# A scan-and-FFN pipeline on one core: the first two and the last two batches drawn together in the schedule

**Profiler page.** How to read it: one execution, slowest core, us unless ns; L and a number is a source line. 1 busy time by engine, 2 the same in 40 slices (tenths; PEclk the granted TensorE clock), 3 DMA queues, 4 the chain that set the end, 5 groups by cost and what they waited for, 6 DMA issues and landing times.

```text
span 4977.9 us, 50492 instructions
## 1 busy us (share of the span) xinstructions
PE 4094.9 (82%) x11584; PEld 1329.8 (27%) x11584; DVE 4264.4 (86%) x5503; ACT 3473.1 (70%) x5275; POOL 4291.9 (86%) x2281
## 2 busy tenths in 40 slices
PE   6867676898888888888888888888888888585878
PEld 2212121232222223222232223232222222121223
DVE  2656897999999999999999999999999998895753
ACT  3555675777777777777777777777777777564553
POOL 0556999999999999999999999999999999996750
PEclk9877786999999999999999999999999998696879
DMA  1232334443344334443344433443334433442220
GB/s 58 54 78 64 86 83 105 102 96 78 91 105 105 85 80 98 104 104 83 81 102 104 100 75 86 105 105 88 82 95 104 103 77 81 103 105 52 53 52 5
DMA packets 136627, 425.15 MB, mean 85 GB/s; under 512 B 15886, under 2 KB 35279, under 8 KB 135952
## 3 DMA queue, kind: packets, MB, share of 16 engines
q1 hardware_dynamic: 136335, 421.92, 34.9%
HBM read 145.04 MB, written 8.39 MB: 31 GB/s over the span
## 4 chain that ended last, share of the span: by engine, by line
POOL 29%; PE 25%; issue 19%; DVE 15%; ACT 6%; DMA 3%; SPq 2%; DVEq 0%; POOLq 0%; ACTq 0%
POOL work L783 16%; POOL work L773 10%; DVE work L593 7%; PE b_ps L334 4%; PE y_ps L306 4%; PE a_ps L328 3%; PE b_ps L322 3%; POOL dd_src L792 2%; PE s_ps L394 2%; DMA dd_sb<-dd_src 2%; DVE s_ps L649 2%; SPq L264 2%; PE s_ps L381 2%; PE a_ps L315 1%; DVE sg_sb L683 1%
## 5 line engine op out<-in xcount | busy, mean ns | idle before, releaser
L783 POOL TENSOR_TENSOR work<-dd_sb,bc_sb 128x1024 f32<-128x1024 f32 x1024 | 2406.0, 2359 | 179.1 <-DMA dd_sb<-dd_src 108.9
L593 DVE TENSOR_TENSOR_SCAN work<-dA_ps,work 128x512 f32<-128x512 f32 x2048 | 2400.7, 1207 | 84.0 <-ACT dA_ps L441 58.6
L441 ACT ACTIVATE dA_ps<-dd_sb,a_sb 128x512 f32<-128x512 f32 x2048 | 1356.5, 681 | 597.5 <-DVE work L593 504.5
L773 POOL TENSOR_TENSOR work<-work,bc_sb 128x1024 f32<-128x1024 f32 x704 | 1660.2, 2359 | 13.0 <-DVE work L593 13.0
L306 PE MATMUL y_ps<-work,sel_sum 128*32 128x512 f32 x4096 | 625.6, 686 | 231.7 <-POOL work L773 189.7
L334 PE MATMUL b_ps<-sg_sb,wd_sb 128*128 128x512 f32 (+1 forms) x1536 | 748.9, 617 | 62.7 <-DVE sg_sb L683 62.6
L322 PE MATMUL b_ps<-xT_sb,wg_sb 128*128 128x512 f32 (+1 forms) x1024 | 610.8, 680 | 127.7 <-DVE acc_sb L668 81.5
L328 PE MATMUL a_ps<-xs_sb,wu_sb 128*128 128x512 f32 (+1 forms) x1024 | 563.4, 633 | 9.6 <-DVE sg_sb L683 9.5
L683 DVE TENSOR_TENSOR sg_sb<-sg_sb,a_ps 128x512 f32<-128x512 f32 (+1 forms) x512 | 344.1, 672 | 223.9 <-PE a_ps L328 222.7
L334 PEld LDWEIGHTS b_ps<-sg_sb,wd_sb 128*128 128x128 f32 (+1 forms) x1536 | 291.9, 196 | 473.3 <-issue 307.1
L473 ACT ACTIVATE sg_sb<-b_ps 128x512 f32<-128x512 f32 (+1 forms) x512 | 303.6, 593 | 156.9 <-PE b_ps L322 147.9
(11 more groups left out here) (99 smaller groups left out, 4275.9 us busy)
## 6 DMA issues: line engine op xcount, KB each, us to landing
dd_sb<-dd_src SPq DMA_DIRECT2D x512, 512.0 KB, 8.6
bc_sb<-bc_rows SPq DMA_DIRECT2D x256, 512.0 KB, 4.9
xr_sb<-in_L_attn_x SPq DMA_DIRECT2D x16, 256.0 KB, 6.1
bc_rows<-dbc_sb SPq DMA_DIRECT2D x128, 32.0 KB, 1.6
out<-xr_sb SPq DMA_DIRECT2D x16, 256.0 KB, 6.9
wg_sb<-in_L_ffn_Wg SPq DMA_DIRECT2D x1, 1376.0 KB
wu_sb<-in_L_ffn_Wu SPq DMA_DIRECT2D x1, 1376.0 KB
wd_sb<-in_L_ffn_Wd SPq DMA_DIRECT2D x2, 512.0 KB
```

Source lines behind the costliest of these rows:

```text
L441: act.activation(dA_ps[:, g % NDA, :], dd_sb[:, b, c, 0, :], ACT.Exp, scale=a_sb[:, l, b, j, c:c + 1]).then_inc(dA_ready, 1)
L593: dve.tensor_tensor_scan(tile, dA_ps[:, g % NDA, :], tile, 0.0, ALU.mult, ALU.add).then_inc(scanned, 1)
L773: pool.tensor_tensor(work[:, g % RING], work[:, g % RING], bc_sb[:, j, 0, :].unsqueeze(1).broadcast_to([128, 2, T]), ALU.mult).then_inc(po ...
L783: pool.tensor_tensor(work[:, g % RING], dd_sb[:, b, 2 * (i % 2):2 * (i % 2) + 2, 1, :], bc_sb[:, j, 1, :].unsqueeze(1).broadcast_to([128, ...
```

**Timings so far.**

| what | us |
|---|---|
| time, median of 3 runs | 4988.75 |
| time of the profiled execution | 4979.66 |
| its span | 4977.9 |
| GpSimd busy | 4291.9 (86%) |
| VectorE busy | 4264.4 (86%) |
| TensorE busy | 4094.9 (82%) |
| ScalarE busy | 3473.1 (70%) |
| first phase's first product (GpSimd) | at 176.6 |
| no phase product, windows 1 and 2 | 242.4 to 304.3, 61.9 |
| no phase product, window 5 | 443.9 to 490.7, 46.8 |
| no phase product, window 64 | 4519.3 to 4563.2, 43.9 |
| no phase product, windows 67 and 68 | 4703.6 to 4761.0, 57.4 |
| last phase product ends | at 4827.5, 150.4 before the end |

**Task.**

```python
# L0_attn_x: (16, 512, 128); everything in float32
def _L0_ffn_ref(x, Ws, bs, Wg, Wu, Wd):          # E = 8, F = 344, K = 2
    logits = xt @ Ws + bs
    topk_w, topk_idx = jax.lax.top_k(logits, K)
    topk_w = jax.nn.softmax(topk_w, axis=-1)
    combine = jnp.sum(jax.nn.one_hot(topk_idx, E) * topk_w[..., None], axis=1)
    h = jax.nn.silu(jnp.einsum('td,edf->tef', xt, Wg)) * jnp.einsum('td,edf->tef', xt, Wu)
    return jnp.einsum('ted,te->td', jnp.einsum('tef,efd->ted', h, Wd), combine)

def _mamba_block(x, p):                          # D_INNER = 256, D_STATE = 16
    xn = _rmsnorm(x, p['norm_w'])
    xp, z = jnp.split(xn @ p['Win'], 2, axis=-1)
    xc = jax.nn.silu(_causal_depthwise_conv(xp, p['conv_w'], p['conv_b']))
    dt, Bm, Cm = jnp.split(xc @ p['Wx'], [DT_RANK, DT_RANK + D_STATE], axis=-1)
    delta = jax.nn.softplus(dt @ p['Wdt'] + p['bdt'])
    # scan: h = exp(delta * A) * h + (delta * xc) * B;  y = sum over states of h * C
    y = _selective_scan(xc, delta, -jnp.exp(p['A_log']), Bm, Cm, p['Dp'])
    return x + (y * jax.nn.silu(z)) @ p['Wblk']

x = x + 0.5 * ffn(_layernorm(x))
x = x + (four mamba blocks of _layernorm(x)) @ Wout + bout
x = x + 0.5 * ffn(_layernorm(x))
```

**Modification.** The phases of batches 0, 1, 14 and 15 get windows of their own: batch 0 has -1, 2, 4, 7, batch 1 has 1, 3, 6, 10, batch 14 has 53, 56, 60, 62 and batch 15 has 57, 59, 61, 63. The batches between stand in window 4n - 3 + 3l. Phases two windows behind the layer that they need (and the first layers of batches 0 and 1) take their preparation from a second table, `NEAR`, and what they need of the layer before from `POST_NEAR`. FFN units are placed anew (`FFN1_AT`, `FFN2_AT`), and the ticks of all other tables have new values too.

```diff
--- before.py
+++ after.py
@@ -26,25 +26,35 @@
 
 
 
+
 W, PERIOD = 128, 32
-CORE = {"exp": -12, "scan": -1, "dbu": -14, "dve_prod": 8, "pool_prod": 11, "c": -3, "sum": 28, "y0": 89, "y1": 19}
-PREP = {"sq": -11, "ms": 8, "rms": 7, "xn": 16, "xp0": 15, "conv0": 16, "xp1": 26, "conv1": 24, "silu_xc": 30, "z0": 38,
-        "zc0": 30, "z1": 40, "zc1": 34, "silu_z": 62, "wx": 46, "dbc": 45, "rows": 25, "dt0": 53, "sp0": 49, "delta0": 62,
-        "du0": 72, "dt1": 77, "sp1": 71, "delta1": 81, "du1": 106, "dd0": 90, "dd1": 123, "bc": 79}
-POST = {"wblk": 88, "h": 96, "attn": 107, "x2": 108}
-FFN_AT = {"gb": 3, "xs": 5, "g0": 10, "g1": 10, "g2": 10, "burst": 8, "u0": 18, "u1": 18, "u2": 25, "hh0": 19, "hh1": 20,
-          "hh2": 27, "down": 32, "acc": 37}
-START = {"load": -130, "bn": -81, "nb": -63, "xtok": -48, "xt": -39, "xT": -46, "lg": -35, "lg_sb": -36, "mx": -35,
-         "mi": -35, "gap": -34, "we": -38, "eq": -24, "den": -32, "inv": -28, "comb": -24, "ct": -14, "gates": -18}
-END = {"yt": 15, "xo": 10, "bn": 42, "nb": 82, "xtok": 90, "ht": 105, "h": 104, "store": 75}
+CORE = {"exp": -12, "scan": 0, "dbu": -16, "dve_prod": 8, "pool_prod": 12, "c": -3, "sum": 24, "y0": 91, "y1": 18}
+PREP = {"sq": -30, "ms": 7, "rms": 6, "xn": 17, "xp0": 11, "conv0": 18, "xp1": 22, "conv1": 26, "silu_xc": 30, "z0": 30,
+        "zc0": 31, "z1": 39, "zc1": 33, "silu_z": 62, "wx": 40, "dbc": 42, "rows": 6, "dt0": 48, "sp0": 51, "delta0": 62,
+        "du0": 83, "dt1": 77, "sp1": 77, "delta1": 85, "du1": 116, "dd0": 38, "dd1": 115, "bc": 42}
+NEAR = {"sq": 25, "ms": 18, "rms": 26, "xn": 35, "xp0": 38, "conv0": 41, "xp1": 46, "conv1": 50, "silu_xc": 62, "z0": 56,
+        "zc0": 56, "z1": 59, "zc1": 63, "silu_z": 94, "wx": 72, "dbc": 75, "rows": 35, "dt0": 73, "sp0": 82, "delta0": 90,
+        "du0": 91, "dt1": 83, "sp1": 86, "delta1": 97, "du1": 107, "dd0": 88, "dd1": 111, "bc": 77}
+POST = {"wblk": 81, "h": 91, "attn": 88, "x2": 97}
+POST_NEAR = {"wblk": 13, "h": 25, "attn": 40, "x2": 49}
+FFN_AT = {"gb": 0, "xs": 7, "g0": 4, "g1": 5, "g2": 8, "burst": 8, "u0": 15, "u1": 17, "u2": 19, "hh0": 18, "hh1": 19,
+          "hh2": 29, "down": 27, "acc": 39}
+START = {"load": -130, "bn": -52, "nb": -50, "xtok": -50, "xt": -44, "xT": -49, "lg": -44, "lg_sb": -38, "mx": -33,
+         "mi": -27, "gap": -29, "we": -29, "eq": -22, "den": -28, "inv": -24, "comb": -23, "ct": -16, "gates": -21}
+END = {"yt": 17, "xo": 22, "bn": 22, "nb": 26, "xtok": 68, "ht": 79, "h": 74, "store": 76}
 
 
 def phase_table():
 
-    table = {}
-    for n in range(B):
-        for l in range(NL):
-            table[4 * n + 3 * l] = (n, l)
+
+
+
+    table = {4 * n - 3 + 3 * l: (n, l) for n in range(2, B - 2) for l in range(NL)}
+    end = 4 * B
+    for n, windows in ((0, (-1, 2, 4, 7)), (1, (1, 3, 6, 10)), (B - 2, (end - 11, end - 8, end - 4, end - 2)),
+                       (B - 1, (end - 7, end - 5, end - 3, end - 1))):
+        for l, w in enumerate(windows):
+            table[w] = (n, l)
     return table
 
 
@@ -53,13 +63,27 @@
 OF = {PHASE[w]: k for w, k in ORDER.items()}
 
 
-FFN = sorted([(W * (4 * n - 5) + 22, 1, n) for n in range(B)] + [(W * (4 * n + 13) + 22, 2, n) for n in range(B)])
+def is_near(n, l):
+
+    return n < 2 if l == 0 else ORDER_W[n, l] - ORDER_W[n, l - 1] == 2
+
+
+ORDER_W = {phase: w for w, phase in PHASE.items()}
+IS_NEAR = {w: is_near(n, l) for w, (n, l) in PHASE.items()}
+
+FEEDS_NEAR = {w: is_near(n, l + 1) if l < NL - 1 else n >= B - 2 for w, (n, l) in PHASE.items()}
+
+
+FFN1_AT = {0: -4 * W - 96, 1: -2 * W - 96, 2: W}
+FFN2_AT = {B - 3: W * (4 * B - 4) + 32, B - 2: W * (4 * B - 1) + 96, B - 1: W * (4 * B + 1) + 96}
+FFN = sorted([(FFN1_AT.get(n, W * (4 * n - 8)) + 22, 1, n) for n in range(B)] +
+             [(FFN2_AT.get(n, W * (4 * n + 10)) + 22, 2, n) for n in range(B)])
 UNIT_OF = {t0: f for f, (t0, _, _) in enumerate(FFN)}
 EXPERT_OF = {t0 + PERIOD * e: (f, e) for f, (t0, _, _) in enumerate(FFN) for e in range(E)}
 NORMS = sorted([(t0 + START["bn"], "start", f) for f, (t0, _, _) in enumerate(FFN)] +
                [(t0 + E * PERIOD + END["bn"], "ln2", f) for f, (t0, kind, _) in enumerate(FFN) if kind == 1])
 NORM_OF = {(what, f): m for m, (_, what, f) in enumerate(NORMS)}
-FIRST, LAST = FFN[0][0] + START["load"], FFN[-1][0] + E * PERIOD + END["h"] + 1
+FIRST, LAST = FFN[0][0] + START["load"], FFN[-1][0] + E * PERIOD + max(END["h"], END["store"]) + 1
 XSLOTS, HSLOTS = 6, 4
 
 EXP_LN = "natural_log_exp_and_others"
@@ -79,15 +103,22 @@
     return (ORDER[w], w, s // length) if w in PHASE and s % length == 0 else None
 
 
-def prep_at(t, offset):
-
-    w, s = divmod(t - offset, W)
-    return (ORDER[w + 1], w + 1) if s == 0 and w + 1 in PHASE else None
-
-
-def post_at(t, offset):
-    w, s = divmod(t - offset, W)
-    return (ORDER[w - 1], w - 1) if s == 0 and w - 1 in PHASE else None
+def prep_at(t, what, more=0):
+
+    for near, table in enumerate((PREP, NEAR)):
+        w, s = divmod(t - table[what] - more, W)
+        if s == 0 and w + 1 in PHASE and IS_NEAR[w + 1] == near:
+            return ORDER[w + 1], w + 1
+    return None
+
+
+def post_at(t, what):
+
+    for near, table in enumerate((POST, POST_NEAR)):
+        w, s = divmod(t - table[what], W)
+        if s == 0 and w - 1 in PHASE and FEEDS_NEAR[w - 1] == near:
+            return ORDER[w - 1], w - 1
+    return None
...
-                if t == -W - 4:
+                if t == -2 * W:
                     dve.wait_ge(w_scan, 16 * SCAN_LOADS)
```

More of the change, by code:

```diff
@@ L245, in _ @@
                     sp.dma_start(out_rows[n], xr_sb[:, n % XSLOTS]).then_inc(stored, 16)
-                if at := prep_at(t, PREP["rows"]):
+                if at := prep_at(t, "rows"):
                     k, w = at
@@ L255, in _ @@
                 for b in range(NBLK):
-                    if at := prep_at(t, PREP[f"dd{b}"]):
+                    if at := prep_at(t, f"dd{b}"):
                         k, w = at
@@ L266, in _ @@
                 for j in range(NJ):
-                    if at := prep_at(t, PREP["bc"] + 16 * j):
+                    if at := prep_at(t, "bc", 16 * j):
                         k, w = at
@@ L364, in prep_pe @@
             def prep_pe(t):
-                if at := prep_at(t, PREP["ms"]):
+                if at := prep_at(t, "ms"):
                     k, w = at
@@ L370, in prep_pe @@
                 for b in range(NBLK):
-                    if at := prep_at(t, PREP[f"xp{b}"]):
+                    if at := prep_at(t, f"xp{b}"):
                         k, w = at
@@ L376, in prep_pe @@
                                   start=True, stop=True).then_inc(xp_full, 1)
-                    if at := prep_at(t, PREP[f"z{b}"]):
+                    if at := prep_at(t, f"z{b}"):
                         k, w = at
@@ L382, in prep_pe @@
                                   start=True, stop=True).then_inc(z_full, 1)
-                    if at := prep_at(t, PREP[f"dt{b}"]):
+                    if at := prep_at(t, f"dt{b}"):
                         k, w = at
@@ L388, in prep_pe @@
                                   start=True, stop=True).then_inc(dt_full, 1)
-                if at := prep_at(t, PREP["wx"]):
+                if at := prep_at(t, "wx"):
                     k, w = at
@@ L398, in post_pe @@
             def post_pe(t):
-                if at := post_at(t, POST["wblk"]):
+                if at := post_at(t, "wblk"):
                     k, w = at
@@ L405, in post_pe @@
                     last.then_inc(wblk_full, 1)
-                if (at := post_at(t, POST["attn"])) and PHASE[at[1]][1] == NL - 1:
+                if (at := post_at(t, "attn")) and PHASE[at[1]][1] == NL - 1:
                     k, w = at
@@ L453, in burst_act @@
                 at = EXPERT_OF.get(t - FFN_AT["burst"])
-                at_xc, at_z = prep_at(t, PREP["silu_xc"]), prep_at(t, PREP["silu_z"])
+                at_xc, at_z = prep_at(t, "silu_xc"), prep_at(t, "silu_z")
                 if not (at or at_xc or at_z):
@@ L513, in prep_act @@
             def prep_act(t):
-                if at := prep_at(t, PREP["sq"]):
+                if at := prep_at(t, "sq"):
                     k, w = at
@@ L523, in prep_act @@
                     act.activation(sq_sb, h_sb[:, n % HSLOTS, :], ACT.Square).then_inc(sq_ready, 1)
-                if at := prep_at(t, PREP["rms"]):
+                if at := prep_at(t, "rms"):
                     k, w = at
@@ L530, in prep_act @@
                 for b in range(NBLK):
-                    if at := prep_at(t, PREP[f"conv{b}"]):
+                    if at := prep_at(t, f"conv{b}"):
                         k, w = at
@@ L541, in prep_act @@
                                        scale=cw_sb[:, l, b, KC - 1:KC]).then_inc(conv_start, 1)
-                    if at := prep_at(t, PREP[f"zc{b}"]):
+                    if at := prep_at(t, f"zc{b}"):
                         k, w = at
@@ L548, in prep_act @@
```

(18 more changed lines are left out.)

**Outcome.** Run time went down by 1.6%.

The changed kernel takes 4899.15 us (median of 4 runs, 4894.72 to 4907.46) beside 4982.48 us for the kernel before in the same comparison: a ratio of 0.9835, 95% interval [0.9805, 0.9865]. It is 83 us faster; its profiled execution has a span of 4893.2 us, 84.7 us less than before.

What follows compares the result with a forecast made beforehand. The prediction took GpSimd to set the pace, at about 64 us of products a phase; -162 + 15 + 15 + 70 = -62 us took 4988.75 us to about 4925 us, 8 in 10 between 4860 and 4985 us.

Steps and rivals of the forecast that it cites:

- the main term: GpSimd's gaps between phases: three of the four close, taking off 162 us.
- two of its other steps: Six phases two windows apart, forecast to add 70 us, and the steady windows' retuned ticks, taken as neutral.
- Three of four gaps go: GpSimd's four gaps (210 us): one stays, 48 us long from last product to next phase, which takes off 162 us.
- The first phase starts 15 us later: Start: three or four experts of the second unit stand ahead of the first preparation, 9.4 us each, partly overlapped: plus 15 us.
- The tail grows by 15 us: End: both last FFN units lie wholly behind the last scan, 16 experts and a close, about 165 us: plus 15 us.
- The fear that the last units would give the end's gain back: End-only run's rival: the last FFN unit sets the end, the tail gives back most, near 5000 us; no chance given.
- Phases two windows apart cost 12 us each: Windows 3, 4, 59, 61, 62, 63: chain of 60 to 65 us makes GpSimd wait about 12 us each: plus 70 us.
- The retuned ticks are neutral: Steady windows: their retuned ticks were taken as neutral, adding nothing to the sum.
- the last two errors: Close phases in six windows, forecast at plus 70 us, and the steady windows' retuned ticks, forecast as neutral.
- the other three terms: Gaps closed, minus 162 us; later first phase, plus 15 us; longer tail behind the last scan, plus 15 us.

**Why the prediction was right.**

It forecast a gain of 62 us, 4925 us; the gain was 83 us, 4899 us. The main cause of the measured outcome is the closed windows. With all ticks held the same, giving the first and last two batches their new windows and moving the FFN units took the kernel from 5028 us to 4899 us, 129 us; the new ticks took 45 us of it back (4983 to 5028 us). The forecast was right on the main term, but two of its other steps missed, and that they missed in opposite directions is luck. An interval is the time from one phase's opening product to the next one's, an ordinary one has no empty window in it and does not end at a phase two windows behind the layer that it needs (a close one). Point by point:

- **Three of four gaps go: forecast -162 us. Held.** GpSimd needs 27 products of 2.36 us for a phase and hardly stands while phases follow each other: from 700 to 4200 us of the kernel before it was busy 3368 of 3500 us (VectorE 3300). A stretch without products is therefore not caught up later. The intervals across empty windows went from 484.6 us in four to 110.6 us in one, worth -165.5 us. The one gap left lasted 46 us, forecast 48.
- **The first phase starts 15 us later: held.** It started at 190.9 us instead of 176.6 us, +14.3; 3.5 us of that come from the new ticks, which alone, on the old windows, put it at 180.1 us.
- **The tail grows by 15 us, since both last FFN units lie behind the last scan: held.** 162.9 us instead of 150.4 us behind the last product, +12.5. The fear that the last units would give the end's gain back was tried: with only the end drawn together the kernel was 76 us faster than with the same ticks and no windows moved (4952.6 us beside 5028.12 us).
- **Phases two windows apart cost 12 us each, 70 us in all: the size was off.** They cost 25 us for all six. The forecast had the chain start 20 us into the window and take 60 to 65 us to the first product. In the timeline of TensorE the first of these lines is wblk (the product that gives the layer's output) of the phase in window 59, which window 61 needs, the second the mean of the norm for window 61; the opening product of that window follows from GpSimd's timeline:

```profile
4458.08 3.78 PE L435 MATMUL s_ps<-y_sb,wblk_sb 128*128 128x512 f32 x4 [0.28 <-DVE lg_sb L741]
...
4464.73 1.02 PE L400 MATMUL s_ps<-xpad,mean_w 128*128 128x512 f32 x2
```

```profile
4507.55 2.35 POOL L804 TENSOR_TENSOR work<-work,bc_sb 128x1024 f32<-128x1024 f32 x1
4514.42 4.67 POOL L814 TENSOR_TENSOR work<-dd_sb,bc_sb 128x1024 f32<-128x1024 f32 x2 [4.52 <-DMA dd_sb<-dd_src]
```

  From wblk to the first product are 4514.4 - 4458.1 = 56.3 us, and in the six windows 55.4 to 59.4 us (mean 57.3), against 48.5 us with idle engines: a running scan and FFN stretch the chain by 7 to 11 us, not by 12 to 17. The start at 20.2 us behind the opening of the window it stands in (4437.9 us) was right for this window, but in the five others wblk started 15.0 to 16.5 us behind it. So the intervals were 75.6, 70.7, 75.9, 76.6, 72.8 and 70.8 us instead of some 81.
- **The retuned ticks are neutral: this step failed.** Alone, on the old windows, they cost 45 us. They are two opposite parts. The loss is the late du0, the product of delta and xc that the dd loads carry (tick 83 for 72). It leaves 18.1 us between du0 and the next phase's first product (25.9 us before), and the four dd issues, the dd loads and the load of B and C behind them use all of them, so GpSimd stood 1.9 us at the start of an ordinary phase. With du0 and du1 alone put back, the changed kernel took 4828.57 us, 71 us less. The rest of the new ticks is a gain: with du0 and du1 put back and no window moved, the kernel took 4939.73 us beside 4982.36 us before, 43 us less. This points to the new order of the loads: with only the ticks of the four load steps put back, the changed kernel took 4967.3 us, 68 us more. Ahead of the dd loads, the load of B and C waits for a product of the phase before and holds them up. The wait for loads at the start of an ordinary phase was 2.9 us with du0 late and the old order, 1.9 us with du0 late and the new order, 1.1 us in the kernel before (du0 early, old order) and nothing with du0 early and the new order. The old order with du0 early and all other ticks new was not run.

In the span of the changed kernel the last two errors offset each other in part: the close intervals cost 25 us for 70, ordinary intervals +23 and the last phase +6 for 0. That leaves 16 us; the other three terms came out 7 us better than forecast, which makes -85 us of span for -62.

The Trainium skill's page "Perfetto Trace Analysis", section "Optimization Strategy", says that a kernel whose most contended engine changes over time may gain from interleaving those regimes, and advises to look for the gaps between slices on the engine to be improved. Both agree with the traces here: of the 686 us in which GpSimd stood before, 503 us lay in the stretches without phase products, at the start, at the end and in the four gaps, and drawing the batches together was worth 129 us with the ticks held the same (in the last two slices of the page before, TensorE is busy 7 and 8 tenths and GpSimd 5 and 0); and the 71 us of the late du0 showed as a gap of 1.9 us on average that repeats at the ordinary phases.

**What to carry to other kernels.**

Where one engine sets the pace, draw up the span as intervals between that engine's opening instructions of each stage: empty slots, close stages and ordinary ones then each have a price, and a change of schedule is a sum of them. Price a dependent chain that has to fit into one stage by its length on idle engines plus 14 to 22% (here 48.5 us became 55.4 to 59.4 us), and see where it starts. A step that feeds a load must stand ahead of its consumer by issue, load and whatever load is queued with it, and a load that waits for a buffer must not stand ahead of it in the same queue; two or three us too few cost nothing that stands out in one stage and 70 us in sixty, so never call retuned positions neutral without counting that distance.

**What the runs showed of the hardware.**

Issuing four loads took nearly as long as one of them took from issue to landing. In the changed kernel the SyncE queue spent 7.8 us behind du0 on the issues of four dd loads (delta and du, SBUF to SBUF, 512 KB each; 1687.4 to 1695.1 us; single issues of 0.55, 0.60, 3.96 and 2.52 us), while a dd load took 8.6 us (median) from issue to landing. The pattern repeats: over all dd loads, before and after, the medians by place in the four are 0.55, 0.60, 3.8 to 3.9 and 2.5 us. The DMA engines were 82% busy from 1687.4 to 1695.3 us and 93% from there to the product at 1704.1 us. Part 6 of the page after has the bc load (B and C, 512 KB) at 6.5 us instead of 4.9 us before, when it was issued ahead of the dd loads:

```profile
dd_sb<-dd_src SPq DMA_DIRECT2D x512, 512.0 KB, 8.6
bc_sb<-bc_rows SPq DMA_DIRECT2D x256, 512.0 KB, 6.5
```

With idle engines too, at the start and the gaps, du0 stood 15.6 to 15.8 us ahead of the first product in the kernel before, with the bc load first, and 17.7 to 18.3 us with the new ticks on the old windows, where it is behind dd. What makes single issues take 4 us and others 0.6 us stays open.

One bc load of the changed kernel updated its semaphore 16 times, from 1701.2 to 1704.0 us, and GpSimd, which had stood since 1701.2 us, started 0.1 us behind the last of them. The view of waits had no releaser for this stretch.
